# An attention layer whose projections are slotted by hand: one q projection a step sooner, and packs sent in two halves

### Which function is being tuned?

```python
x = layernorm(x + L0(x, adj, ...))          # mixture of experts, graph product, batch norm, relu
x = layernorm(x + L1(x, adj, adj, Wq, Wk, Wv, Wo))

def L1(x, spatial, edge, Wq, Wk, Wv, Wo):   # 16 heads of 32 features
    q, k, v = (split_heads(x @ W.T) for W in (Wq, Wk, Wv))
    a = einsum("bhnd,bhmd->bhnm", q, k) * 512 ** -0.5 + (spatial + edge)
    p = softmax(a)                          # rows of zeros give zeros
    return (p @ v).merge_heads() @ Wo.T
```

### What was edited?

The slots 4 and 5 change places: q of group 2 is projected in step 4, and o of tile 3 in step 5. By the tables above, tile 3's residual is then added in step 6, it is normalised and stored in step 7, and its x is loaded in step 8. Each pack keeps its four transfers, but sends the two that read the high tile as soon as ScalarE has signalled, and the two that read the low tile when VectorE has signalled.

```diff
@@ -39,7 +39,7 @@
 SLOTS = ([("k", 2, 0)]
-         + [("o", 0, -1), ("o", 1, -1), ("o", 2, -1), ("o", 3, -1), ("q", 2, 0), ("k", 3, 0), ("q", 3, 0)]
+         + [("o", 0, -1), ("o", 1, -1), ("o", 2, -1), ("q", 2, 0), ("o", 3, -1), ("k", 3, 0), ("q", 3, 0)]
          + [("v", 0, 1), ("v", 1, 1), ("v", 2, 1), ("k", 0, 1), ("q", 0, 1), ("v", 3, 1), ("k", 1, 1), ("q", 1, 1)])
@@ -366,13 +366,12 @@
                 wait_apart(sp, s_ps, 64 * b + 16 * (g - 1))
-                wait_apart(sp, stage_lo[m], NT * b + g + 1)
                 dst = kp if m == "k" else qp
-                for part in range(4):
-
-                    src = stage[m][(part % 2) if m == "k" else (part // 2)]
-                    sp.dma_start(f32(dst[part * HD:(part + 1) * HD, ring, :, :]).rearrange("p j n -> p (j n)"),
-                                 f32(src[:, :])).then_inc(packed[m], 16)
+                for half, split in ((0, stage_hi[m]), (1, stage_lo[m])):
+                    wait_apart(sp, split, NT * b + g + 1)
+                    for part in ((half, half + 2) if m == "k" else (2 * half, 2 * half + 1)):
+                        sp.dma_start(f32(dst[part * HD:(part + 1) * HD, ring, :, :]).rearrange("p j n -> p (j n)"),
+                                     f32(stage[m][half][:, :])).then_inc(packed[m], 16)
```

### What does the profiler show before the change?

How to read it: one execution, slowest core, us unless ns; L and a number is a source line. 1 busy time by engine, 2 the same in 40 slices (tenths; PEclk the granted TensorE clock), 3 DMA queues, 4 the chain that set the end, 5 groups by cost and what they waited for, 6 DMA issues and landing times.

```text
span 2491.1 us, 48431 instructions
## 1 busy us (share of the span) xinstructions
PE 2196.4 (88%) x14627; PEld 1728.5 (69%) x14627; DVE 1566.1 (63%) x3998; ACT 1608.4 (65%) x3529; POOL 319.9 (13%) x662
## 2 busy tenths in 40 slices
PE   5999996699898889888988898889888988898986
PEld 4888885477777677666766676677666766776764
DVE  6766775466666566656665666575656665666665
ACT  4555553666676667666766676676666766776765
POOL 2000001001011111111020202020202020202011
PEclk8999998899999999999999999999999999998999
DMA  6344433866666657585858585767566766676752
GB/s 249 131 143 152 152 118 100 114 97 130 99 136 99 127 98 136 97 134 98 140 98 137 102 136 102 127 112 126 100 116 116 118 117 113 115 120 114 115 94 52
DMA packets 147520, 297.72 MB, mean 120 GB/s; under 512 B 12978, under 2 KB 13010, under 8 KB 147154
## 3 DMA queue, kind: packets, MB, share of 16 engines
q1 hardware_dynamic: 135954, 256.96, 56.2%
q0 software_dynamic: 11328, 37.76, 4.9%
HBM read 110.12 MB, written 50.33 MB: 64 GB/s over the span
## 4 chain that ended last, share of the span: by engine, by line
PE 52%; issue 20%; DMA 15%; DVE 6%; SPq 3%; ACT 2%; POOL 0%; DVEq 0%; POOLq 0%; ACTq 0%
PE bank L607 21%; PE bank L653 13%; DMA qp<-stage_q 10%; PE bank L622 8%; PE bank L637 7%; DMA adj_sb<-in_adj_dram 4%; SPq L374 3%; DVE prob L1178 2%; ACT prob L892 1%; DVE stage_q L964 1%; PE bank L645 1%; ACT probT L772 1%; PE bank L579 1%; PE bank L587 1%; DVE z L1217 0%
## 5 line engine op out<-in xcount | busy, mean ns | idle before, releaser
L1178 DVE CUSTOM_DVE_ANT_0 prob<-bank,adj_sb 128x512 f32<-128x512 f32 x1024 | 657.9, 686 | 326.7 <-PE bank L622 238.2
L772 ACT ACTIVATE probT<-bank 128x512 f32<-128x512 f32 x832 | 460.8, 594 | 486.3 <-PE bank L653 484.2
L892 ACT ACTIVATE prob<-prob,neg_max 128x512 f32<-128x512 f32 x1024 | 730.9, 723 | 12.3 <-DVE neg_max L1187 9.7
L622 PE MATMUL bank<-kp,qp 128*128 128x512 f32 x1024 | 370.4, 445 | 210.7 <-DMA qp<-stage_q 121.2
L653 PE MATMUL bank<-ident,prob 128*128 128x128 f32 x4096 | 547.9, 277 | 9.2 <-ACT probT L772 9.1
L653 PEld LDWEIGHTS bank<-ident,prob 128*128 128x128 f32 x4096 | 472.7, 142 | 117.3 <-issue 63.3
L622 PEld LDWEIGHTS bank<-kp,qp 128*128 128x128 f32 x1024 | 186.6, 201 | 258.9 <-issue 181.6
L1192 DVE COPY probT<-bank 128x512 f32<-128x512 f32 x192 | 131.9, 687 | 293.4 <-PE bank L653 254.9
L637 PE MATMUL bank<-probT,v 128*32 128x256 f32 x4096 | 255.2, 391 | 0.1
L607 PE MATMUL bank<-xT,wqT 128*128 128x512 f32 x768 | 221.0, 427 | 0.0
L607 PE MATMUL bank<-xT,wkT 128*128 128x512 f32 x768 | 209.9, 411 | 0.0
(11 more groups left out here) (114 smaller groups left out, 2120.7 us busy)
## 6 DMA issues: line engine op xcount, KB each, us to landing
kp<-stage_k SPq DMA_DIRECT2D x256, 256.0 KB, 6.8
qp<-stage_q SPq DMA_DIRECT2D x256, 256.0 KB, 7.6
x_raw<-in_x_dram SPq DMA_DIRECT2D x16, 1024.0 KB, 7.2
adj_raw<-in_adj_t_dram SPq DMA_DIRECT2D x16, 1024.0 KB, 9.4
outT_spill<-outT SPq DMA_DIRECT2D x16, 1024.0 KB, 5.3
v<-outT_spill SPq DMA_DIRECT2D x16, 1024.0 KB, 13.6
z<-in_x_dram POOLq DMA_DIRECT2D x64, 256.0 KB, 3.0
adj_sb<-in_adj_dram SPq DMA_DIRECT2D x64, 256.0 KB, 8.4
```

The source lines that it names most:

```text
L622: mm(s_bank[j][:, :], qp[:, g % 2, j, t * P:(t + 1) * P], kp[:, g % 2, j, :], start=True, stop=True).then_inc(s_ps, 1)
L772: return nc.scalar.activation(dst, src, ACT.Copy, scale=scale)
L892: nc.scalar.activation(prob[:, s % 2, j, :], prob[:, s % 2, j, :], ACT.Exp, scale=2.0, bias=neg_max[:, s % 2, j:j + 1], accum_out=row_sum[ ...
L1178: nc.vector.tensor_tensor_reduce(prob[:, s % 2, j, :], s_bank[j][:, :], adj_sb[:, t, :], 1.0, LOWEST, ALU.add, ALU.max, row_max[:, g % 2, ...
```

### How fast was the old version?

| | us |
|---|---|
| median of 3 runs | 2494.46 (2490.01 to 2495.6) |
| profiled execution | 2492.63 |
| its span, first to last instruction | 2491.1 |
| PE busy | 2196.4 (88%) |
| DVE busy | 1566.1 (63%) |
| ACT busy | 1608.4 (65%) |
| POOL busy | 319.9 (13%) |

### Faster or slower?

The edit saved 2.5% of the run time.

| | before | after |
|---|---|---|
| median of 4 runs, us | 2492.30 (2490.01 to 2495.60) | 2427.82 (2426.71 to 2437.01) |
| profiled execution, us | 2492.63 | 2437.01 |
| its span, us | 2491.1 | 2435.4 |

The ratio is 0.9754, with the interval 0.9737 to 0.9771. The forecast was 2430. The kernel before has one run more here than in the table ahead of the prediction. The profiled execution of after is the slowest of its four, 9.2 us above their median, so its rows can hold up to 0.66 us a batch too much (9.2 over 14 full batches); the two spans differ by 55.7 us where the medians differ by 64.5.

What follows compares the result with a forecast made beforehand. TensorE's waits for q packs (28, 111.6 us) were taken to bound layer 1. Gains 14 x 1.5 + 7 + 8 + 27 + 1.5 = 64.5 us from 2492.63 gave 2428, median 2430; range 2350 to 2480 (8 in 10).

Steps and rivals of the forecast that it cites:

- Step 7's wait goes, and is worth 8.8 a batch: At group 2's first scores, TensorE's q wait vanishes; tile 3's `add_y` is due 8.8 us sooner.
- part one: The earlier q: its pack lands before step 7; step 5's 0.93 us wait for tile 3's residual also goes.
- Store and load are late by a pack: Tile 3's z transfers meet group 3's packs: store 6.5 us, load 7.2; VectorE stands 7.6 us at `add_y`.
- 6.1 us of it on TensorE's path: VectorE's 7.6 us less 1.51 slack delays TensorE 6.1 us a batch, at step 10's maxima and fourth scores.
- The clock behind that wait, taken as 1.0: After the late load's wait, TensorE at granted clock 0.50 loses 1.0 us a batch, of at most 2.0.
- The rival that was to end on the slower side: Tile 3's load lands at 1416.6, a batch loses 3.7 us; 2503 us in all; chance 0.11.
- The first and the last batch, 15: First batch, without a store, gains 7 us; last, without load or `add_y`, gains 8.
- Step 15, 27 us: At the next batch's first scores, halves land q about 2.0 us sooner, covering the 1.43 wait; 15 x 1.8 = 27.
- The rival in which the halves do nothing: At step 15, queue already full or its order unchanged: 27 us less gain, 2457 us; chance 0.09.
- As that queue begins with k's pack, it ends 2.0 sooner too: Two steps after step 15, VectorE's 3.98 us adj wait, every second batch, stays about as long but comes sooner.
- don't count any more: At step 7 the packs' halves add nothing, since the earlier q already removes that wait.
- part three: The packs' halves: 27 us at step 15 plus 1.5 for the first batch's packs.

Runs made afterwards that it cites:

- e3: The changed kernel with a buffer of its own for tile 3's x, loaded in step 4 without waiting for the store; 2296.50 us, ratio 0.9208.
- e5: The changed kernel with half the data in group 3's q pack (two heads work on an old q); 2330.50 us, ratio 0.9370.
- e2: The kernel before with only the new slot order (earlier q), packs not in halves; 2521.32 us, ratio 1.0116.
- h0: The kernel before, old slots, with only group 0's packs sent in two halves; 2459.45 us, ratio 0.9867.
- h1: The kernel before, old slots, with only group 1's packs sent in two halves; 2469.13 us, ratio 0.9909.
- h2: The kernel before, old slots, with only group 2's packs sent in two halves; 2458.66 us, ratio 0.9857.
- e8: The kernel before with the new slots and a buffer of its own for tile 3's x, packs not in halves; 2371.76 us, ratio 0.9535.
- e1: The changed kernel with the old slot order, so only the packs' halves are new; 2408.25 us, ratio 0.9661.

### Why was the prediction right in its sum, and where it was wrong?

**Step 7's wait goes, and is worth 8.8 a batch: right.** No wait for q is left there, and step 6 is 1.06 shorter, the 0.93 of part one with it. The gain is 9.29 - 1.00 = 8.3; of the 0.5 that it falls short, 0.42 is the late x of tile 0 in batch 14. Such loads have a term in the prediction, 0.2 a batch for tile 1's, and the five short waits for tile 1 are of that kind. The 1.00 at step 9 is one that I did not foresee: the fourth scores of that step wait 1.08 us for VectorE, which has no slack left there. e3 keeps that loss, so it is not the late load's; with tile 3's load in time, its steps 6 to 10 together gain 1.07 + 6.66 + 1.94 - 1.00 + 0.01 = 8.7, the whole of the forecast.

**Store and load are late by a pack: right.** The store took 5.7 us (forecast 6.5), the load 7.9 (7.2; its bound of 7.7 was too low), and VectorE stood 8.23 us (7.6). e5 shows that q's pack is the cause for the load; for the store, 5.7 us there too, the cause stays open. The Trainium skill ("DMA: Bandwidth & Descriptors", section on queues, rings and completion order) says that a DMA engine takes turns between the queues, packet by packet. I inferred from it that both transfers would stay near their 2.8 and 3.0 in the clear; 5.7 and 7.9 don't agree with that, as the earlier trace rows did not.

**6.1 us of it on TensorE's path: right in size**, 4.95 + 1.08 = 6.03, but the wait stands at the transposes of the sum itself, ahead of the fourth scores that I named.

**The clock behind that wait, taken as 1.0: this step failed.** Distance 10 lost 8.73, of which 6.03 is the two waits. The 2.7 that are left go with the slow clock behind them, and are more than the 2.0 that I had as the most. The work that I thought VectorE and ScalarE would have to catch up with didn't cover it. With the 0.5 that the gain fell short, a full batch has a net loss of 0.44 in place of a gain of 1.5 to 1.7; without batch 14's late x it would be about nil. Over 14 batches that is +6 us where I had -21. The profiled execution is one of four and may hold part of this, but e2's runs point the same way: the earlier q by itself is slower. The rival that was to end on the slower side is thus what the slot alone does; I had given it 0.11.

**The first and the last batch, 15: about right.** The last gained 8.7 us at steps 6 to 8 (forecast 8); the first, whose load came late too (its distance 10 is 11.9 us, against 7.0 before), about 1.7 over its steps 4 to 10, in place of 7.

**Step 15, 27 us: right.** Distance 15 fell by 1.79, the first batch's by 1.98, and in h0 group 0's halves alone bring 32 us. The rival in which the halves do nothing falls.

**"As that queue begins with k's pack, it ends 2.0 sooner too", so that the wait for adj stays: this step failed.** I took the queue as full from group 0's k pack on. It had a gap, ahead of group 1's k pack, and that pack's halves close it. The wait for adj fell from 38.6 to 14.8 us, and steps 0, 2 and 3 gained 1.80 a batch, 25 us. h1 shows it apart: group 1's halves alone bring 23 us and take the wait to 16.1, group 0's alone leave it at 40.0. Distance 3 falls by more than the wait itself does; in the kernel before it is 13.6 to 14.0 us in four batches, 12.5 in one, near 11 in three and 7.4 in the six where adj is not waited for. The waits for adj are equally long in those eight, 3.7 to 4.0 us; what differs is the clock behind them. Batch 4 (13.84) and batch 8 (11.11) of before, TensorE's fourth scores and the stretch from there:

```profile
971.02 0.79 PE L622 MATMUL bank<-kp,qp 128*128 128x512 f32 x1 [3.17 <-DVE row_max L1178]
970.40:977.30 6.90, 6.28 (x42) 3.66 (x43) 4.05 (x12) 1.41 (x2) 0.80 (x2) 0.51 0.86 167
...
1484.00 0.50 PE L622 MATMUL bank<-kp,qp 128*128 128x512 f32 x1 [3.39 <-DVE row_max L1178]
1483.90:1490.00 6.10, 6.00 (x58) 4.43 (x59) 3.84 (x13) 3.82 (x9) 0.79 (x2) 1.00 0.78 152
```

TensorE waits 3.17 us and goes on at half the clock, or 3.39 us and goes on at full clock. Why the clock fell behind one and not behind the other, these runs don't show.

**The halves "don't count any more" at step 7: nearly right, and it hides the main point.** With q where it was they are worth 33 us there (h2); with the earlier q, only the 0.3 to 1.0 us a batch of e8. So the two parts of the change aim at the same 14 waits: where the earlier q has taken them, some 25 of those 33 us are no longer there to win (distances 7 and 8 of e8 and e3 differ by 0.57 a batch, 8 us). That e1 is 20 us faster than both together is another matter: the earlier q puts the late x in the place of the wait that it takes.

**The sum.** Parts one and two came to about 6 - 1.7 - 8.7 = -4 us, where I had -36; part three to -27 - 25 = -52, where I had -28.5. Together -56, and the span fell by 55.7. The forecast of 2430 was met by luck: two errors of about 32 and 24 us cancelled, and not each term held.

### What carries over to other kernels?

Moving a projection a step sooner also moves every load and store that hangs on its neighbour; ask which transfer is then issued beside the largest packs, and give its target a buffer of its own before the move: here that turned 20 us lost into 112 won (e3 against e1). When two parts of a change aim at the same wait, time each alone. A queue that is "full" should be read in short stretches: the gap that mattered was some 2 us long, between two stretches that I had looked at.

### What did the runs show of the hardware that I had not expected?

A 256 KB transfer of GpSimd's that is issued beside a pack of four times 256 KB took 5.7 us (store) and 7.9 us (load), against 2.8 and 3.0 in the median of before; with half of that pack the load took 3.0 and the store 5.7. A wait of TensorE of 5 us in the midst of dense work was followed by 4.5 us at a granted clock of 0.50 and 4 more at a mean of 0.61 and cost some 2.7 us on top, no less than the 2.0 after one of 6.66 us; and of two waits of 3.2 and 3.4 us at the same place the shorter was followed by 0.51 and the longer by 1.00. And in e3 the longest waits left on TensorE are six "issue" waits (time in which it waited for nothing that the profile shows) of 5.3 to 7.1 us in layer 1, one in every second batch; the kernel before has them too (37.8 us in 6), and no change tried here touched them.
